# First loads, constant rows and weight rounding moved to other places at the head of a transformer kernel

**Profiler page.** One profiled execution on the slowest core, in us unless ns is written; L12 is line 12 of the kernel. 1 busy time (PEld: TensorE's weight loads), 2 busy tenths in 40 slices (PEclk: granted clock), 3 DMA queues, 4 the chain that ended last, 5 costly groups with the idle time before them and its releaser, 6 DMA issues.

```text
span 1795.7 us, 44012 instructions
## 1 busy us (share of the span) xinstructions
PE 1595.8 (89%) x15136; PEld 1290.6 (72%) x15136; DVE 1491.1 (83%) x5215; ACT 903.7 (50%) x2465; POOL 977.2 (54%) x1069
## 2 busy tenths in 40 slices
PE   2467999999999999999999999999999999999875
PEld 1355777787777777877777778777777787777654
DVE  2667798988889998888899998888899989888652
ACT  0123455555555555555555655555556555555542
POOL 2456655655565656555666565556665655564200
PEclk9879999999999999999999999999999999999987
DMA  6345456554554564555545655555546555542311
GB/s 172 57 65 91 87 85 105 93 90 93 96 84 85 92 105 93 90 93 95 88 79 94 105 98 85 93 99 90 77 89 105 97 90 89 99 83 50 57 35 30
DMA packets 286501, 157.32 MB, mean 88 GB/s; under 512 B 38964, under 2 KB 281928, under 8 KB 286280
## 3 DMA queue, kind: packets, MB, share of 16 engines
q1 hardware_dynamic: 286280, 154.51, 49.1%
HBM read 111.44 MB, written 41.96 MB: 85 GB/s over the span
## 4 chain that ended last, share of the span: by engine, by line
PE 52%; DVE 26%; issue 10%; DMA 5%; SPq 4%; POOL 2%; ACT 2%; POOLq 0%; DVEq 0%; ACTq 0%
PE psD L1182 7%; DVE dump L831 6%; PE psD L1214 5%; PE psD L1203 5%; PE psV L1170 4%; PE psD L1224 4%; PE psD L1118 4%; PE psD L1129 4%; PE psS L1143 4%; PE psX L1155 4%; DVE dif L902 3%; PE psD L1248 3%; DMA qs<-scr 2%; PE psD L1089 2%; DVE hhl L884 2%
## 5 line engine op out<-in xcount | busy, mean ns | idle before, releaser
L603 ACT ACTIVATE pT<-psX 128x512 f32<-128x512 f32 x512 | 305.4, 596 | 406.1 <-PE psX L1155 404.6
L506 POOL TENSOR_TENSOR pT<-pT,keep 128x512 f32<-128x512 f32 x256 | 334.5, 1312 | 94.3 <-ACT pT L603 86.9
L465 POOL TENSOR_SCALAR veps<-mv 128x2 f32<-128x2 f32 x128 | 28.9, 226 | 589.7 <-DVE mv L776 589.7
L491 POOL TENSOR_SCALAR xn<-xr,mv,rstd 128x256 f32<-128x256 f32 x256 | 312.1, 1226 | 7.3 <-POOL rstd L475 0.2
L831 DVE CUSTOM_DVE_ANT_0 dump<-psS,bias 128x128 bf16<-128x128 f32 x1024 | 234.3, 284 | 40.3 <-PE psS L1143 39.1
L823 DVE TENSOR_REDUCE mx<-psS 128x4 f32<-128x512 f32 x256 | 173.2, 677 | 102.5 <-PE psS L1143 100.7
L1143 PE MATMUL psS<-ks,qs 65*128 65x128 f16 x2048 | 204.4, 223 | 56.5 <-DMA qs<-scr 38.0
L647 ACT ACTIVATE dif<-dif 128x256 f32<-128x256 f32 x512 | 206.5, 408 | 75.6 <-DVE dif L902 75.4
L902 DVE SCALAR_TENSOR_TENSOR dif<-psD,bd2s,xT 128x256 f32<-128x256 f32 x512 | 213.1, 470 | 14.3 <-PE psD L1224 13.6
L1155 PE MATMUL psX<-qs,ks 67*128 67x128 f16 x2048 | 201.9, 221 | 20.0 <-ACT pT L603 15.5
L1143 PEld LDWEIGHTS psS<-ks,qs 65*128 65x128 f16 x2048 | 146.1, 99 | 99.1 <-issue 29.4
(11 more groups left out here) (101 smaller groups left out, 3177.1 us busy)
## 6 DMA issues: line engine op xcount, KB each, us to landing
scr<-packed SPq DMA_DIRECT2D x128, 256.0 KB, 2.8
ks<-scr SPq DMA_DIRECT2D x256, 128.0 KB, 4.5
qs<-scr SPq DMA_DIRECT2D x256, 128.0 KB, 4.6
adapter<-in_adapters SPq DMA_DIRECT2D x64, 192.5 KB, 2.7
xr<-in_x SPq DMA_DIRECT2D x32, 256.0 KB, 2.8
ctxT<-in_ctx SPq DMA_DIRECT2D x32, 256.0 KB, 3.1
qs<-mrows SPq DMA_DIRECT2D x512, 2.0 KB
out_y<-xr SPq DMA_DIRECT2D x32, 256.0 KB, 5.0
```

The source lines that it names most:

```text
L491: nc.gpsimd.tensor_scalar(xn[:, XN[s], b], xr[:, p % NX, b], mv[:, s, b, 0:1], rstd[:, s, b:b + 1], ALU.subtract, ALU.mult).then_inc(norme ...
L506: nc.gpsimd.tensor_tensor(blk, blk, keep[:, p % 2, j // 4].unsqueeze(1).to_broadcast([P, 4, P]), ALU.mult).then_inc(masked.sem, 1)
L603: nc.scalar.activation(pT[:, j % 4], X[:], ACT.Exp, scale=SCALE).then_inc(exp_done[l].sem, 1)
```

**Starting point.**

| | before |
|---|---|
| median of three runs | 1799.05 us |
| the profiled execution | 1797.68 us |
| its span | 1795.7 us |
| PE busy | 1595.8 us, 89% |
| DVE busy | 1491.1 us, 83% |
| POOL busy | 977.2 us, 54% |
| ACT busy | 903.7 us, 50% |

**Reference program.**

```
x = x + attention0(layernorm(x), ctx, mask)           # biases bq, bk, bv, bo
x = x + ffn0(layernorm(x))                            # weights rounded to -1, 0, 1
x = x + attention1(layernorm(x), ctx, valid lengths)  # keys beyond a length masked
x = x + ffn1(layernorm(x))                            # eight experts; the one with the least reconstruction loss

def _quantize(W):
    gamma = jnp.mean(jnp.abs(W))
    return jnp.clip(jnp.round(W / (gamma + EPS)), -1.0, 1.0)
```

**Patch.**

1. Pair 1's load follows straight behind the loads of the start (`load(1, True)`), and its place in slot 2 is empty. The lengths' loads now stand behind W1 and W2, and the write of `const_dram` ahead of them.
2. The 15 LATE DMAs are issued one at the end of each of slots -4 to 10.
3. The nine constant-row DMAs are gone. POOL sets rows 64 to 66 of all of `qs` with one memset, DVE those of `ks` with one. `const_dram` has only the row of zeros.
4. `len_dram` is written, and waited for, just ahead of layer 1's first key stack (slot 35).
5. Sums, all-reduce and the four length operations of DVE stand in slot -6, and the ten rounding steps together in slot -2.

```diff
@@ sync
-                if p == 0 and not ahead:
+                if p < 2 and not ahead:
...
+                if l and j and p == 0:
+                    sp.wait_ge(len_steps, 4)
+                    sp.dma_start(len_dram, len_rows[:]).then_inc(len_stored, 16)
+                if j and p == 0:
+                    sp.wait_ge(len_stored, 32 if l else 16)
+                    sp.wait_ge(rows_set, 2)
...
+                sp.wait_ge(rows_set, 1)
+                sp.dma_start(const_dram, const_rows[:]).then_inc(len_stored, 16)
+                sp.dma_start(w1_ld.rearrange("p (k f) -> p k f", k=KD), rows(w1t)).then_inc(ffn_w_loaded, 16)
+                sp.dma_start(w2_ld.rearrange("p (k d) -> p k d", k=KF), rows(w2t)).then_inc(ffn_w_loaded, 16)
                 sp.dma_start(lens_c[:], lens.rearrange("(n a) -> n a", a=1)).then_inc(len_loaded, 16)
...
-                sp.wait_ge(rows_set, 3)
...
-                for dst, src in LATE:
-                    sp.dma_start(dst, src).then_inc(w_late, 16)
-                sp.wait_ge(len_steps, 4)
-                sp.dma_start(len_dram, len_rows[:]).then_inc(len_stored, 16)
-                sp.wait_ge(len_stored, 32)
-                for n in range(NR):
-                    sp.dma_start(qs[MASK_ROW:MASK_ROW + 1, n], const_dram[1:2].unsqueeze(1).to_broadcast([1, H, T]))\
-                        .then_inc(rows_loaded, 16)
-                    for k in range(2):
...
+            load(1, True)
...
+                if LATE_SLOT <= t < LATE_SLOT + len(LATE):
+                    dst, src = LATE[t - LATE_SLOT]
...
+                        sp.dma_start(dst, src).then_inc(w_late, 16)
@@ gpsimd
+            nc.gpsimd.memset(qs[MASK_ROW:MASK_ROW + 3].rearrange("p r h t -> p (r h t)").bitcast(F32), pair16(BIG16))\
+                .then_inc(q_rows_set, 1)
+            pool.wait_ge(q_rows_set, 1)
...
-                if t == 0:
+                if t == GAMMA_SLOT:
@@ vector
+            nc.vector.memset(ks[MASK_ROW:MASK_ROW + 3].rearrange("p r h t -> p (r h t)").bitcast(F32), pair16(M_UP))\
+                .then_inc(rows_set, 1)
...
-            dve.wait_ge(len_loaded, 32)
...
-                if t == 0:
+                if t == GAMMA_SLOT:
                     dve.wait_ge(ffn_w_loaded, 32)
...
-                if 2 <= t < 12:
-                    quantise(t - 2)
-                if t == 12:
+                if t == QUANT_SLOT:
+                    for n in range(10):
+                        quantise(n)
                     dve.wait_ge(quant, 10)
```

More of the change, by code:

```diff
@@ L1 @@
+import struct
 from contextlib import ExitStack
@@ L44, with pair16 @@
 M_UP = -32768.0
+def pair16(value):
+    return struct.unpack("<f", struct.pack("<ee", value, value))[0]
 NX = 6
@@ L50 @@
 BODY = 16
+LATE_SLOT = -4
+GAMMA_SLOT = -6
+QUANT_SLOT = -2
 FIRST = -14
@@ L132, in build @@
         len_rows = sb("len_rows", [B, P], F16)
-        const_rows = sb("const_rows", [1, 3, T], F16)
+        const_rows = sb("const_rows", [1, T], F16)
         gam = sb("gam", [P, 8], F32)
@@ L198, in build @@
         len_dram = dram("len_dram", [B, P], F16)
-        const_dram = dram("const_dram", [3, T], F16)
+        const_dram = dram("const_dram", [1, T], F16)
         T_ready = [signal(f"T_ready{s}") for s in range(4)]
@@ L278, in build @@
         len_steps, rows_set, dve_set = sem("len_steps"), sem("rows_set"), sem("dve_set")
-        rows_loaded = sem("rows_loaded")
+        q_rows_set = sem("q_rows_set")
         gamma_part, gamma_sum, quant = sem("gamma_part"), sem("gamma_sum"), sem("quant")
@@ L355, in maxima @@
                 m_turned[l].done(sp, p, b)
+                if l == 0 and p == 0 and b == 0:
+                    sp.wait_ge(q_rows_set, 1)
                 for n in range(4):
@@ L379, in _ @@
                     sp.dma_start(dst, src).then_inc(w_early, 16)
+                sp.wait_ge(rows_set, 1)
+                sp.dma_start(const_dram, const_rows[:]).then_inc(len_stored, 16)
+                sp.dma_start(w1_ld.rearrange("p (k f) -> p k f", k=KD), rows(w1t)).then_inc(ffn_w_loaded, 16)
+                sp.dma_start(w2_ld.rearrange("p (k d) -> p k d", k=KF), rows(w2t)).then_inc(ffn_w_loaded, 16)
                 sp.dma_start(lens_c[:], lens.rearrange("(n a) -> n a", a=1)).then_inc(len_loaded, 16)
                 sp.dma_start(lens_r[:], lens.rearrange("(a n) -> a n", a=1).to_broadcast([P, B])).then_inc(len_loaded, 16)
-                sp.dma_start(w1_ld.rearrange("p (k f) -> p k f", k=KD), rows(w1t)).then_inc(ffn_w_loaded, 16)
-                sp.dma_start(w2_ld.rearrange("p (k d) -> p k d", k=KF), rows(w2t)).then_inc(ffn_w_loaded, 16)
-                sp.wait_ge(rows_set, 3)
-                sp.dma_start(const_dram.rearrange("(o c) t -> o c t", o=1), const_rows[:]).then_inc(len_stored, 16)
-                for dst, src in LATE:
-                    sp.dma_start(dst, src).then_inc(w_late, 16)
-                sp.wait_ge(len_steps, 4)
-                sp.dma_start(len_dram, len_rows[:]).then_inc(len_stored, 16)
-                sp.wait_ge(len_stored, 32)
-                for n in range(NR):
-                    sp.dma_start(qs[MASK_ROW:MASK_ROW + 1, n], const_dram[1:2].unsqueeze(1).to_broadcast([1, H, T]))\
-                        .then_inc(rows_loaded, 16)
-                    for k in range(2):
-                        sp.dma_start(ks[MASK_ROW + 1 + k:MASK_ROW + 2 + k, n],
-                                     const_dram[2:3].unsqueeze(1).to_broadcast([1, H, T])).then_inc(rows_loaded, 16)
+            load(1, True)
             for t in range(FIRST, END):
@@ L425, in _ @@
                     store(p)
+                if LATE_SLOT <= t < LATE_SLOT + len(LATE):
+                    dst, src = LATE[t - LATE_SLOT]
+                    with nc.allow_non_contiguous_dma(reason="biases, one or a few for each partition, once"):
+                        sp.dma_start(dst, src).then_inc(w_late, 16)
             for k in range(2):
@@ L925, in add_up @@
                 nc.vector.tensor_tensor(blk, bank["up"][:], blk, ALU.add).then_inc(y_ready.sem, 1)
-            for k, value in enumerate((0.0, BIG16, M_UP)):
-                nc.vector.memset(const_rows[:, k], value).then_inc(rows_set, 1)
+            nc.vector.memset(const_rows[:], 0.0).then_inc(rows_set, 1)
             nc.vector.memset(bqr[:], 0.0).then_inc(bq_steps, 1)
@@ L1063, in _ @@
                             .then_inc(gamma_part, 1)
-                if 2 <= t < 12:
-                    quantise(t - 2)
-                if t == 12:
+                    dve.wait_ge(len_loaded, 32)
+                    nc.vector.tensor_copy(len_f[:], lens_c[:]).then_inc(len_steps, 1)
+                    nc.vector.tensor_scalar(lenpos[:], lens_r[:], 0.0, None, ALU.is_gt).then_inc(len_steps, 1)
+                    dve.wait_ge(len_steps, 2)
+                    nc.vector.tensor_scalar(len_k[:], len_f[:], 0.0, -BIG16, ALU.is_gt, ALU.mult).then_inc(len_steps, 1)
+                    dve.wait_ge(len_steps, 3)
+                    nc.vector.tensor_scalar(len_rows[:], kpos[:], len_f[:, 0:1], len_k[:, 0:1], ALU.is_ge, ALU.mult)\
+                        .then_inc(len_steps, 1)
+                if t == QUANT_SLOT:
+                    for n in range(10):
+                        quantise(n)
                     dve.wait_ge(quant, 10)
@@ L1138, in scores @@
                     if l == 0 and p == 0:
-                        pe.wait_ge(rows_loaded, 16 * 3 * NR)
+                        pe.wait_ge(rows_set, 2)
+                        pe.wait_ge(q_rows_set, 1)
                 t0 = b * P
```

**After the run.** Change in run time: -1.2%.

The kernel changed runs in 1778.56 us (median of six runs, 1774.12 to 1781.46), against 1798.55 us before (six runs, 1795.59 to 1808.60). The ratio is 0.9878, 95% interval 0.985 to 0.9906, so it is faster by 1.2%. That is some 20 to 22 us, and the interval allows 17 to 27. Forecast were 1776 us.

What follows compares the result with a forecast made beforehand. PE was busy 89% of the span, so only the start, held by SP's queue, could shrink: 15.2 up to first maxima plus 7.3 to first mix, 22.5 us off 1797.7, gives 1775.2, stated as 1776.0 against the median; range 1768 to 1788.

Steps and rivals of the forecast that it cites:

- rival A: All-reduce and rounding hold back the first maxima in full, to 41.1 us; gain 19.8 us, time 1778; chance 0.14.
- (a): DVE's memset of three `ks` rows at the start: ends at 9.7 to 10.6 us and costs 1.1 us.
- (b): POOL's memset of the `qs` rows at the start: 7.4 us, hidden before its reader at 13.9, cost nothing.
- (c), (d): DVE's start: without the lengths, statistics at 13.1 and queries at 20.8 us; sums in slot -6 cost 0.5 us.
- (e): Front of SP's queue: LATE, `len_dram` round trip and nine rows leave (18.2, 3.7, 5.7 us); first scores at 36.3.
- (f): DVE's rounding in slot -2 waits for the all-reduce and ends last, putting the first maxima at 38.4 us.
- part 1: The start up to the first maxima: these move from 53.58 to 38.4, 15.2 us, between 12.5 and 16.7.
- Part 2: From first maxima to first mix: 7.3 us shorter, between 3.6 and 9, with sums and all-reduce gone from there.
- Part 3: LATE loads in slots -4 to 10 and `len_dram` in slot 35: cost nothing, LATE 2 us at most.
- B: The gain between first maxima and first mix doesn't pass on to later pairs; gain 15.2 us, time 1783; chance 0.19.
- C: W1, W2 and pair 1's load hold back DVE's sums or the spills; gain 13 or less, 1785 to 1793; chance 0.10.
- D: LATE's issues don't fit SP's pauses and delay `output` of pair 0; price 27 us, time 1802; chance 0.04.

Runs made afterwards that it cites:

- e6: The changed kernel with sums, length operations and all-reduce one slot later, in slot -5 instead of -6; 1779.87 us, ratio 0.9895.
- after_again: The changed kernel run once more, unchanged, for a second trace; 1777.20 us.
- e1: The kernel before with only sums and all-reduce moved to slot -6 and the rounding steps to slot -2; 1793.53 us, ratio 0.9953.
- e5: The changed kernel with two LATE loads in each slot from -4 to 3 instead of one; 1776.15 us, ratio 0.9876.
- e2: The changed kernel with sums, all-reduce and rounding put back into slots 0 and 2 to 11; 1780.90 us, ratio 0.9892.

**Why the prediction was right.**

The time lies 2.6 us from the forecast and in the likeliest case's own range. (The forecast's own sum, 1775.2 + 1.4, is 1776.6 and not 1776.0.) Taken alone the time would fit rival A's 1778 better still; that it isn't A is read from the trace, below. The steps came out as follows.

- **(a) DVE's memset** ended at 10.06 (4.88 + 5.18), inside 9.7 to 10.6. The wait that followed in the profiled execution, up to 12.0 for EARLY, was not foreseen; it made the statistics 14.51 instead of 13.1.
- **(b) POOL's memset** took 5.21 us where I allowed 7.4, and hid as said: the mask was converted by 9.3.
- **(c), (d)** Queries started at 21.95 (20.8 said), the sums at 22.05 (21.0), the low half of the queries at 27.16 (26.2). All are late by the wait in (a). The sums waited for no load. They kept DVE from the low half of the queries for 0.9 us (ACT was done at 26.23), but e6 shows that the query stack would not have gone earlier without that.
- **(e) The queue** is the step that carries the result, and it held: key spill 21.55 (20.4), query spill 27.91 (26.95), query stack 30.70 (29.6), scores 37.34 (36.3), each one microsecond late; in the second trace scores are at 35.89. The key stack went at 23.84 and the query stack 6.86 behind it, as the 6.8 of the sum has it. So the working of this step came out, and not only its end.
- **(f) Rounding** was to gate the first maxima, at 38.4, and didn't: it was through at 37.5. The first all-reduce started at 28.64 (28.2 said), with 5.97 us of idle time in front that I put down to a code load, where I had used the 6.99 of the way back. I overrated the all-reduce itself, for which I had allowed up to 4.4 us: DVE used the first result 0.43 us after its start. Two errors met: the scores were later and rounding earlier than I had them, and the sum for part 1, 15.2, met 15.5; that it came so close is in part luck. In after_again it was 16.9, past the upper bound of 16.7. (The Trainium skill, GPSIMD Engine Reference, section on how an instruction is dispatched, has about 6 us for the first call to freshly loaded code; the traces, with 5.58 to 5.99 in front of the first all-reduce, agree. The way back, 6.67 to 7.30 us, is not what it states.)
- **Part 2** was 7.3 and is 7.4 (25.5 - 18.1), and 7.0 by itself in e1. Its two terms held as well: from first maxima to first masking 6.55 us less (20.24 and 13.69) where 6.4 were said, from there to the first mix 0.86 less where 0.9 were said.
- **Part 3 was the term mis-sized.** I cost LATE in its slots at nothing, with 2 us as the upper bound. Its tail held pair 1's query spill back: spill to stack took 1.7 us longer in the profiled execution and 1.2 in the second, and e5 takes that away. It was the query half and not, as I had put it, the key stack.
- **Rivals.** A needed an all-reduce of several microseconds, which it doesn't have. But it was near, as e6 shows. Of B, the part on pair 1 fell in e1 and e2: its scores moved by 7.3 and 16.4 us. That the later pairs absorb all of it is excluded too, by e1's time (5 to 12 us lower). That they absorb a part is not: in the profiled executions e1 kept 3.5 of 7.3 us to the end and e2 11.5 of 16.4, and two traces of the kernel after part by as much on the way. C was there in small, as EARLY's landing. D needs LATE in slot 16.

**What to carry to other kernels.**

A queue that issues transfers in order is a chain like any other: add its issues up to the first one that the work needs, and move all behind it that nothing waits for yet. Two such removals add up only until the next chain is as long; here 11.6 and 9.5 us gave 16.7. The one-time all-reduce left POOL idle some 6 us ahead of it and some 7 us behind it, so such a step belongs where its engine has nothing to do on either side. Loads moved back should end well ahead of their first use, and not stand between a write and its reading back.

**What was not expected of the hardware.**

- POOL stood idle for 5.58 to 5.99 us ahead of the first all-reduce, in the seven traces in which the row shows it waiting for nothing, and for 6.67 to 7.30 us behind the second in twelve, with nothing shown that it waited for. The all-reduce itself took 0.4. That both are code being swapped is my reading; no run tests it.
- The completion of nine small and medium loads moved between 9.5 and 12.0 us from trace to trace with the same issues in front of them; with W1 and W2 held back until they had landed, it was at 10.3 or earlier, twice.
- The query stack followed the key stack by 6.7 to 7.2 us in all thirteen traces, whenever the query spill between them was issued.
- One kernel's executions part by up to 10 us over the full bodies (16.0 against 25.7 at pair 8), with the same program and the same start within 3 us, and with the granted clock lower in the one that lost.
